# A fused transformer block on one core: second-stage constants in another buffer, last residuals loaded after them, first layer norm in pairs, gate arithmetic on GpSimd

### What does this kernel compute?

```python
x = hidden                                    # [1, 1024, 512] f32
mod = (silu(c) @ wmod).reshape(1, 6, 1, 512)  # six vectors: sa, ca, ga, sb, cb, gb
ga = (2 * (ga >= 0) - 1) * maximum(abs(ga), 0.25)      # the same for gb
h = layernorm(x) * (1 + ca) + sa
x = x + ga * attention(h)   # 4-bit weights, 32 heads, 8 key/value groups, RoPE, causal softmax
h = layernorm(x) * (1 + cb) + sb
# ffn: base = h @ W_base.T + b_base; router softmax, top 2 of 8 experts;
#      experts = ((h A) * combine) B * 2
x = x + gb * (base + experts)
```

### What was edited?

Six things are changed, and the scheduler's favours with them.

- The first layer norm handles two tiles for each variance and each power on GpSimd. Tiles 0 to 3 are normalised by one VectorE instruction each, with no shift; tiles 4 to 7 by ScalarE, their shift by VectorE in pairs.
- `gate_sign` moves from VectorE (five instructions) to GpSimd (six).
- The first projections wait for the low part of the weights only before the third of their three passes.
- The first weight codes are loaded ahead of the last two pieces of `mod`.
- The second stage's constants (`lora_w`, `bias_row`, `rank`, `spread`) lie in `prob_02` in place of `prob_64`, `mix_all` in `prob_64`; they are loaded after the transposes of tile 2 in place of tile 4, and ahead of the last two residuals.
- `SETTLE`, `PREFERENCE`, `LEAD` and all favours of the scheduler have new values, and some task costs; the order on every engine follows from these.

```diff
-        work.add(*(("dve", 0.3) if n else ("pool", 0.45)), "variance", t, n, [("aggregate", t, n, 0)])
...
+        elif i % 2:
+            work.add("pool", 0.28, "variance", t // 2, n, [("aggregate", t, n, 0)])
+            work.add("pool", 0.75, "deviation", t // 2, n, [("variance", t // 2, n, 0)])
+            if t >= ST // 2:
+                work.add("dve", 0.17, "shift", t // 2, n, [("deviation", t // 2, n, 0)])
+            for j in (t - 1, t):
+                if t < ST // 2:
+                    work.add("dve", 0.48, "normed", j, n, [("deviation", t // 2, n, 0)])
+                else:
+                    work.add("act", 0.75, "normed", j, n, [("shift", t // 2, n, 0)])
...
-    table.add("dve", 2.2, "gate_sign", 0, 0, [("columns", 2, KT - 1, 0)])
+    table.add("pool", 3.2, "gate_sign", 0, 0, [("columns", 2, KT - 1, 0)])
...
-                  + [("mix_add", ORDER[i - 4], 0, 0)] * (i >= 4))
+                  + [("mix_add", ORDER[i - 4], 0, 0)] * (i >= 4) + [("low_ffn", 1, 0, 0), ("turn", 2, 2, 0)] * (i >= 6))
...
-NEAR, LATE, SETTLE = 0.45, 0.085, 26.4
-PREFERENCE, LEAD = 3.4, 31.9
+NEAR, LATE, SETTLE = 0.45, 0.085, 37.3
+PREFERENCE, LEAD = 5.7, 1
...
-        lora_w, bias_row = prob_64[:, 0:512], prob_64[:, 512:1024]
+        lora_w, bias_row = prob_02[:, 0:512], prob_02[:, 512:1024]
...
-        mix_all = prob_02[:, 0:1024]
+        mix_all = prob_64[:, 2560:3584]
...
             for c in range(KT):
+                if c == KT // 2:
+                    first_codes(0)
                 mod_piece(0, c)
-            first_codes(0)
...
-            for i in range(4, ST):
+            for i in (4, 5):
...
-            sp.wait_ge(pt_filled, bank_t(LAST, 4, 4))
+            sp.wait_ge(pt_filled, bank_t(LAST, 2, 2))
             for dst, src in ((lora_w, lora_b), (bias_row, ffn_b.to_broadcast([P, H])), (rank, rank_t), (spread, spread_t)):
                 sp.dma_start(dst, src).then_inc(ffn_loaded, 16)
+            for i in (6, 7):
+                sp.wait_ge(mixed, i - 3)
+                residual(i)
...
+            def normed(t):
+                dve.wait_ge(ln_rstd, deviations_of(t // 2, 0))
+                dve.tensor_scalar(x_in[:, t, :], x_in[:, t, :], stats[:, t, 0:1], stats[:, t, 3:4],
+                                  ALU.subtract, ALU.mult).then_inc(ln_normed_a, 1)
...
-                    pe.wait_ge(*((w_first_lo_a, j + 1) if low_on_pool(j) else (w_first_lo_b, j - 1)))
+                    pe.wait_ge(w_first_hi, j + 1)
...
+                pe.matmul(dst, w_hi[:, kt, cols], h_hi[:, kt, tokens_], start=kt == 0, stop=False)
+                pe.matmul(dst, w_hi[:, kt, cols], h_lo[:, kt, tokens_], start=False, stop=False)
+                if kt == 0:
+                    pe.wait_ge(*((w_first_lo_a, j + 1) if low_on_pool(j) else (w_first_lo_b, j - 1)))
+                mm = pe.matmul(dst, w_first_lo[kt // 2][:, kt % 2, cols], h_hi[:, kt, tokens_], start=False, stop=kt == KT - 1)
```

More of the change, by code:

```diff
@@ L201 @@
             "low_ffn": "codes_o"}
-LOAD, LOADED = 5.0, ("codes_o", "scales", "codes", "gate_ffn", "weigh")
+LOAD, LOADED = 5.0, ("codes_o", "scales", "codes", "gate_ffn", "weigh", "gate_lora", "bias_gate")
 DEPTH = 2
@@ L212, in layernorm_tasks @@
         work.add("dve", 0.15, "aggregate", t, n, [("stats", t, n, 0)])
-        work.add(*(("dve", 0.3) if n else ("pool", 0.45)), "variance", t, n, [("aggregate", t, n, 0)])
-        work.add("pool", 0.65, "deviation", t, n, [("variance", t, n, 0)])
-        work.add("act", 0.2, "shift", t, n, [("deviation", t, n, 0)])
-        work.add("act", 0.6, "normed", t, n, [("shift", t, n, 0)] + [("turn", 5, 5, 0)] * n)
+        if n:
+            work.add("dve", 0.3, "variance", t, n, [("aggregate", t, n, 0)])
+            work.add("pool", 0.65, "deviation", t, n, [("variance", t, n, 0)])
+            work.add("act", 0.33, "shift", t, n, [("deviation", t, n, 0)])
+            work.add("act", 0.72, "normed", t, n, [("shift", t, n, 0), ("turn", 5, 5, 0)])
+        elif i % 2:
[8 more added lines that the diff above has]
+                    work.add("act", 0.75, "normed", j, n, [("shift", t // 2, n, 0)])
 def second_layernorm_tasks(work):
@@ L229, in second_layernorm_tasks @@
     work["affine", ORDER[0], 1][2].append(("codes_o", REP - 1, 0, 0))
-X_ARRIVAL, MOD_ARRIVAL = (6.4, 7.9, 9.4, 10.9), 12.2
-CODES_ARRIVAL, ROPE_ARRIVAL, CONSTANTS = (17.2, 18.4, 22.2, 23.4, 24.6, 26.0), 21.0, 27.0
+X_ARRIVAL, MOD_ARRIVAL = (5.5, 6.9, 8.4, 9.9), (10.8, 12.1, 14.9, 16.2)
+CODES_ARRIVAL, ROPE_ARRIVAL, CONSTANTS = (14.0, 18.4, 22.2, 23.4, 24.6, 26.0), 21.0, 27.0
 def first_layernorm_tasks(work):
@@ L286, in program_tasks @@
     for c in range(KT):
-        table.add("dve", 1.9, "columns", 0, c, [("silu_copy", 0, 0, 0)], MOD_ARRIVAL + 1.3 * c)
+        table.add("dve", 1.6, "columns", 0, c, [("silu_copy", 0, 0, 0)], MOD_ARRIVAL[c])
         table.add("dve", 1.5, "columns", 2, c, [("silu_rows", 1, 0, 0), ("columns", 0, c, 0)], 28.0 + 1.3 * c)
@@ L294, in program_tasks @@
             table.add("dve", 0.68, "w_scaled", j, part, [("w_low", 0, 0, 0)] * (j == PROJ - 1), CODES_ARRIVAL[j])
-        table.add("act", 0.54, "w_high", j, 0, [("w_scaled", j, 1, 0)])
-        table.add(*(("pool", 1.1) if low_on_pool(j) else ("dve", 1.3)), "w_low", j, 0, [("w_high", j, 0, 0)])
+        table.add("act", 0.6, "w_high", j, 0, [("w_scaled", j, 1, 0)])
+        table.add(*(("pool", 1.8) if low_on_pool(j) else ("dve", 1.3)), "w_low", j, 0, [("w_high", j, 0, 0)])
     more(0, table)
@@ L357, in program_tasks @@
         table.add("pool", 1.27, "gate_ffn", kt, 0, [("turn_v", 1, 0, 0), ("gate_copy", 0, 0, 0), ("codes_o", 1, 0, 0)] + [("low_ffn", kt - 2, 0, 0)] * (kt >= 2)
-                  + [("mix_add", ORDER[3], 0, 0)] * (kt >= 2))
+                  + [("mix_add", ORDER[1], 0, 0)] * (kt >= 2))
         table.add("act", 0.75, "high_ffn", kt, 0, [("gate_ffn", kt, 0, 0)])
@@ L368, in program_tasks @@
     table.add("act", 0.5, "gate_copy", 0, 0, [("gate_rows", 0, 0, 0), ("rot_low", 3, 1, 0)])
-    table.add("pool", 1.27, "gate_lora", 0, 0, [("turn", 4, 4, 0), ("low_ffn", 1, 0, 0), ("gate_copy", 0, 0, 0)])
+    table.add("pool", 1.27, "gate_lora", 0, 0, [("turn", 2, 2, 0), ("low_ffn", 1, 0, 0), ("gate_copy", 0, 0, 0)])
     table.add("act", 0.53, "b_high", 0, 0, [("exp", *UNITS[-1], 0), ("gate_lora", 0, 0, 0)])
     table.add("pool", 1.3, "b_low", 0, 0, [("b_high", 0, 0, 0)])
-    table.add("pool", 1.3, "bias_gate", 0, 0, [("turn", 4, 4, 0), ("low_ffn", 1, 0, 0), ("gate_copy", 0, 0, 0)])
+    table.add("pool", 1.3, "bias_gate", 0, 0, [("turn", 2, 2, 0), ("low_ffn", 1, 0, 0), ("gate_copy", 0, 0, 0)])
     for t in ORDER:
@@ L380, in program_tasks @@
             table.add("pe", 0.172 * n, "router", c, kt, h + free + [("low_ffn", KT - 1, 0, 0)])
-        table.add("act", 0.12 + 0.12 * n, "logits_copy", c, 0, [("router", c, KT - 1, 0)])
+        table.add("act", 0.12 + 0.12 * n, "logits_copy", c, 0, [("router", c, KT - 1, 0)] + [("turn", 4, 4, 0)] * (i == 0))
         table.add("pe", 0.1 * n, "logits_turn", c, 0, [("logits_copy", c, 0, 0)])
@@ L446 @@
-TILE_FAVOUR = {"acc_turn/0": 4.1, "acc_turn/3": -3.6, "acc_turn/4": 10.8, "acc_turn/5": -9.3, "acc_turn/6": -17.7,
[9 rows of a table removed]
+NEAR, LATE, SETTLE = 0.45, 0.085, 37.3
+PREFERENCE, LEAD = 5.7, 1
+FAVOUR = {"add": -8.2, "codes": 19.3, "codes_o": 17.8, "combine": 0.5, "ctx_low": 12.4, "first_part": 6.2, "high_o":
+          3.8, "low": 2.5, "low_o": 4.2, "out": 2.1, "output": -5.3, "project": -1.4, "rot_high": -6.9, "rot_low":
+          1.1, "rotate": -18, "scale_o": 1.4, "scores": -0.7, "turn": 1.6}
+FIRST_FAVOUR = {"add": 1.2, "codes_o": 8.9, "constants": 0.3, "ctx_high": 6, "ctx_low": 14.1, "deviation": -6.4,
+                "exp": -2.6, "gate_sign": -1, "gather": 20.5, "high_o": 7.5, "inverse": 1.3, "norm": 14.5, "output":
+                8.8, "project": 2.1, "rot_high": -19.5, "rot_low": 0.5, "rot_sum": -3.1, "rotate": 30.1, "scale_o":
+                -8.2, "scales": 24.1, "scores": 8.7, "shift": 5.3, "silu": 16, "silu_copy": 14.3, "silu_rows": -10.9,
+                "sum": -7.4, "swap": -2, "turn": -1.7, "turn_rest": -1.3, "turn_v": 4.5, "turn_x": -8.1, "v_high":
+                -1.4, "v_low": -1.1, "values": -0.8, "w_high": 11.2, "w_low": -0.8, "w_scaled": -4.8, "weigh": -0.5,
+                "x_full": -0.7, "x_high": -0.5}
@@ new lines @@
+LAST_FAVOUR = {"acc_turn": 1.8, "add": 23.4, "affine": 3.4, "aggregate": 5.4, "b_low": -16.2, "bias": -7.5,
+               "bias_gate": -11.9, "codes": 10.5, "codes_o": -5.5, "ctx_high": 2, "ctx_low": 23.3, "dense": -1.4,
+               "early": 2.4, "experts": -11.9, "final": -10, "first_part": 4.1, "gate_copy": 5.4, "gate_ffn": -25,
+               "gate_lora": 17.9, "h_high": -20.2, "high": 1.8, "high_o": -7.1, "inverse": 27.4, "logits_copy": -2.3,
+               "logits_turn": -6.7, "lora": -5.5, "low": 6.8, "low_ffn": 11.7, "low_o": -10.9, "max": 32.5, "mix_add":
```

(121 more changed lines are left out.)

### What does the profiler show before the change?

One profiled execution on the slowest core, in us unless ns is written; L12 is line 12 of the kernel. 1 busy time (PEld: TensorE's weight loads), 2 busy tenths in 40 slices (PEclk: granted clock), 3 DMA queues, 4 the chain that ended last, 5 costly groups with the idle time before them and its releaser, 6 DMA issues.

```text
span 962.1 us, 17693 instructions
## 1 busy us (share of the span) xinstructions
PE 929.6 (97%) x5406; PEld 801.0 (83%) x5406; DVE 873.0 (91%) x2147; ACT 750.7 (78%) x1577; POOL 763.7 (79%) x745
## 2 busy tenths in 40 slices
PE   4988999999999999999999999999999999999998
PEld 3766888898888988898888988898888988997776
DVE  5997999999989999899989999999998999888874
ACT  6667898788977887788887897788878887788641
POOL 4877789767996889868996889878996799667830
PEclk9999999999999999999999999999999999999999
DMA  9331100101010010101010010101010002011002
GB/s 323 123 124 52 56 1 1 56 1 39 18 35 23 22 34 18 39 2 50 7 40 18 23 35 18 39 12 45 1 45 13 23 1 67 16 62 57 25 8 81
DMA packets 20879, 39.73 MB, mean 41 GB/s; under 512 B 3241, under 2 KB 6705, under 8 KB 20785
## 3 DMA queue, kind: packets, MB, share of 16 engines
q1 hardware_dynamic: 20784, 38.60, 12.5%
HBM read 36.50 MB, written 2.10 MB: 40 GB/s over the span
## 4 chain that ended last, share of the span: by engine, by line
PE 72%; POOL 11%; DVE 8%; issue 5%; ACT 3%; DMA 0%; POOLq 0%; SPq 0%; DVEq 0%; ACTq 0%
PE ring L1780 14%; PE bank L1816 10%; PE bank L1694 6%; PE bank L1696 6%; PE bank L1695 6%; PE ring L1800 5%; PE ring L1801 5%; PE ring L1802 5%; PE bank L1839 4%; PE bank L1840 4%; POOL acc L1063 3%; POOL prob L1070 3%; POOL w_hi L1042 1%; DVE proj_f L1479 1%; POOL proj_f L1029 1%
## 5 line engine op out<-in xcount | busy, mean ns | idle before, releaser
L1070 POOL TENSOR_SCALAR prob<-prob,inv_sum 128x1024 f32<-128x1024 f32 (+7 forms) x256 | 192.5, 760 | 98.0 <-DVE inv_sum L1504 95.8
L1251 ACT ACTIVATE prob<-prob,neg_max 128x1024 f32<-128x1024 f32 (+7 forms) x256 | 198.1, 778 | 60.3 <-DVE neg_max L1545 58.2
L1552 DVE TENSOR_TENSOR pt_lo<-bank,pt_hi 128x512 fp32r<-128x512 f32 x288 | 196.7, 683 | 19.2 <-ACT pt_hi L1123 18.5
L1123 ACT ACTIVATE pt_hi<-bank 128x512 fp32r<-128x512 f32 x288 | 171.7, 598 | 38.7 <-PE bank L1696 32.7
L1816 PE MATMUL bank<-ident,prob 128*128 128x128 f32 x1152 | 171.8, 273 | 3.0 <-DVE pt_lo L1552 2.4
L1816 PEld LDWEIGHTS bank<-ident,prob 128*128 128x128 f32 x1152 | 140.0, 140 | 31.7 <-DVE pt_lo L1552 5.6
L1780 PE MATMUL ring<-h_hi,w_hi 128*128 128x512 f32 x336 | 138.6, 412 | 2.6 <-POOL w_hi L1042 1.4
L1800 PE MATMUL ring<-k_hi,q_hi 128*128 128x512 f32 (+5 forms) x384 | 137.2, 357 | 4.0 <-DVE neg_max L1545 3.7
L1545 DVE CUSTOM_DVE_ANT_0 prob<-ring,mask 128x512 f32<-128x512 f32 (+5 forms) x256 | 135.2, 530 | 3.4 <-PE ring L1802 3.0
L1839 PE MATMUL bank<-ctx_hi,wo_codes 128*128 128x256 f32 x512 | 133.9, 288 | 3.5 <-ACT part_b L1285 3.0
L1780 PE MATMUL ring<-h_lo,w_hi 128*128 128x512 f32 x336 | 132.3, 394 | 0.0
(11 more groups left out here) (207 smaller groups left out, 2177.5 us busy)
## 6 DMA issues: line engine op xcount, KB each, us to landing
w_int<-in_qkv_w SPq DMA_DIRECT2D x28, 384.0 KB, 3.0
w_int<-in_o_w SPq DMA_DIRECT2D x32, 256.0 KB, 2.6
acc<-in_mod_t SPq DMA_DIRECT2D x12, 512.0 KB, 6.5
prob<-in_hid SPq DMA_DIRECT2D x4, 512.0 KB, 5.1
out_x<-acc SPq DMA_DIRECT2D x8, 256.0 KB, 2.0
prob<-in_first_s SPq DMA_DIRECT2D x5, 256.0 KB, 9.0
cos_s<-in_hid SPq DMA_DIRECT2D x4, 256.0 KB, 3.9
sin_s<-in_hid SPq DMA_DIRECT2D x4, 256.0 KB, 3.1
```

The lines of the kernel that those rows point to most:

```text
L1070: ins = pool.tensor_scalar(probs(t, g), probs(t, g), inv_sum[:, u:u + 1], 1.0, ALU.mult, ALU.mult)
L1123: act.activation(dst, src, ACT.Copy).then_inc(done, 1)
L1251: ins = act.activation(probs(t, h + i), probs(t, h + i), ACT.Exp, bias=neg_max[:, u:u + 1], scale=-1.0, accum_out=row_sum[:, u:u + 1])
L1552: dve.tensor_tensor(pt_lo[:, u, :], pt_ps[u][:, :], f32(pt_hi[:, u, :]), ALU.subtract).then_inc(pt_lo_done, 1)
```

### How fast was the old version?

| | before |
|---|---|
| time, median of 3 runs | 964.35 us (964.18 to 966.64) |
| profiled execution, its own time | 963.85 us |
| its span in the trace | 962.1 us |
| TensorE (PE) busy | 929.6 us, 97% |
| VectorE (DVE) busy | 873.0 us, 91% |
| ScalarE (ACT) busy | 750.7 us, 78% |
| GpSimd (POOL) busy | 763.7 us, 79% |
| chain that ended last | PE 72%, POOL 11%, DVE 8%, issue 5%, ACT 3% |

### What did the forecast say?

TensorE, busy for 929.6 of 962.1 us, was taken to set the end, so only its waits could be saved. The sum 5 + 3 + 0.5 - 1 = 7.5 us gave 956.9 us, between 951.0 and 964.0.

### Faster or slower?

The kernel now needs 0.52% less time.

The changed kernel takes 959.78 us (median of 5 runs, 959.29 to 961.48) beside 964.37 us (964.18 to 966.64) for the kernel before on the same chip: ratio 0.9948, with a 95% interval of 0.9936 to 0.9961. It is 4.6 us faster, not 7.5. The profiled execution took 959.78 us, its span is 958.0 us (962.1 before).

What follows compares the result with a forecast made beforehand.

Steps and rivals of the forecast that it cites:

- The middle: Reordered middle groups: little can be won and some can be lost, counted as 1 us off the gain.
- The gates: Gate arithmetic moved from VectorE to GpSimd: TensorE's 3.3 us wait and 1.7 us at half clock fall away, 5 us.
- The opening: TensorE's early waits for normalised tiles (7.3 us) and low part of first weights (3.4 us): 3 of 10.7 us saved.
- The last stage: TensorE idles 6.7 of 83 us there, partly the final store; earlier constants were counted as 0.5 us saved.
- The rival: New order costs each of eight groups 1.5 us in TensorE waits, 12 us in all; near 968 us; slower had chance 0.09.

### Why was the prediction right on the side and wrong on the place?

The gain is in the order of the middle groups, each counted from its first product of transposed probabilities with V to the next group's. With that order alone put back, and every edit and constant of the change kept, the six groups behind the opening took 635.65 us in place of 630.97 for the same matmuls, 4.7 us more, and the kernel took 965.9 us against 964.8 before: the gain of 4.6 us is gone. This is shown. The rest of the way from 959.8 to 965.9 us is not the middle's: in the profiled execution of that kernel, which took 968.2 us, the opening was 5 us longer and the end 1.3 us shorter, both in the order of the change.

Beside the kernel before the six groups are 6.6 us shorter, but there they hold eleven matmuls more. At equal work, an estimate, the change won about 4.6 us in the six groups and 0.7 us in the opening, and lost 1.1 us in the end. So 956.9 us lay near the measured 959.8 us by luck: 8 us booked for the gates and the opening came to some 0.7 us in the profiled executions (about 2.5 us won behind the projections of group 0, 1.8 lost up to them), and the stage booked as a loss of 1 us brought the gain.

**The middle, counted as a loss of 1 us.** The step said that little can be won there, and named no row for it. In three middle groups with equal work TensorE took 319.65 us before and 316.92 us after, 0.9 us less a group, and 2.6 us of its time was idle before, 0.3 us after. The output products waited 1.7 us for ScalarE to empty their bank, about 0.6 us in every group, and projections 0.9 us for their codes; both waits stood in the trace of the kernel before. The new order parts these pairs. That leaves 0.4 of the 2.7 us that were never idle in the profile. In one such group TensorE changes between scores, projections, transposes, products with V and output products 178 times before and 170 after, and fewer changes would fit, but that was not tested by itself.

**The gates, counted as 5 us (3.3 of wait and 1.7 of half clock).** The wait was real and was read rightly; that nothing else ends just behind it was not asked. With only the gates moved, into idle time of GpSimd, and all orders kept, the kernel gains 1.7 us by its ratio of 0.9982 (0.997 to 0.9995), 0.8 us by the medians. In place of the one wait of 3.3 us come short waits for the maxima, 1.6 us in all, and 1.9 us for weight codes on GpSimd, which has its own chain there: low part of q, codes, normalisation, weighing. Half clock came back too, for 3.4 us from 77.7 us on. Moved instead to just ahead of those codes, the gates made the kernel slower, 967.4 us. In the change TensorE waits 2.8 us for GpSimd's last low part of q, which stands there behind a normalisation and codes, and 1.3 us for the normalisation behind the gates. From the last projections of group 0 to its first product with V the change took 19.6 us in place of 21.0 (63.52 to 83.12 against 61.74 to 82.73), about 2.5 us less at equal work: half of the 5 us, in one execution of each and with the other edits in it.

**The opening, counted as 3 us of 10.7 us of waits for normalised tiles and for the low part of the first weights.** Up to the last projection it gave none: the first projection begins at 25.00 us against 25.12, and the last pass over `h_lo` among those of group 0 1.8 us later, 63.52 against 61.74. (One execution of each: another kernel with the same opening order needed 5 us more for the opening.) The last tile is turned 1.2 us earlier, at 20.49 us against 21.71, as forecast. But the fourth tile, on which the high part of the first half of h depends, is now normalised on VectorE at 16.28 us, behind columns of `mod`, and ScalarE begins that high part's input at 18.03 us in place of 15.63. The weight codes, moved ahead, are then scaled on VectorE at 22.80 us, behind low parts of h, and this took 1.49 us where the same form of instruction takes 0.42 us elsewhere; so the high part of the weights began at 24.32 us, not 22.49. What each of these steps costs was read from the timelines and not tested alone. TensorE ran at half clock until 33.07 us, but that was not the bound: with half clock cut to 3.4 us by extra transposes the projections of group 0 took 38.3 us from first to last in place of 38.5, and the kernel took 960.3 us.

**The last stage, counted as 0.5 us won.** (The window that gave 6.7 us of idle time ended 0.9 us behind the span's end, so 5.8 us were idle.) It lost: from group 6 on the stretch takes 243.9 us against 241.8, about 1.1 us more at equal work. TensorE waits 1.9 us in one piece for the low part of the LoRA rows, and its last six matmuls run at half clock. With the middle order put back, that wait was there as well, the half clock was not, and the stretch took 242.6 us with the same matmuls. So some 1.3 us, the whole of the loss at equal work, go with the clock of that execution. What the moved constants bring by themselves was not measured.

**The rival, a worse order on every engine, 968 us,** did not come true here, but it named what was at stake. The edits with the earlier favours took 993.6 us, the earlier code with the new favours 983.6 us. The scheduler's constants fit one task table; neither half of the change can be judged by undoing the other.

### What carries over to other kernels?

When a diff changes costs, predecessors or favours of a list scheduler, the order of every engine is a part of the change, and a busy share of 99% still hides waits of half a microsecond that recur in each group: count them, times the groups, before calling the middle neutral. Where two orders are compared by windows, compare the number of matmuls in them too: eleven of them made 2 us here. To judge one edit in such a kernel, freeze the order and move one task; to judge the order, transplant it. Before booking a long wait as saved, look for what each engine has queued right behind it, since the wait for the next operand often ends only a little earlier.

### What did the runs show of the hardware?

Three of the gate instructions on 8 columns took 1.2 us each on VectorE, and 0.20 to 0.25 us on GpSimd after. The timelines of VectorE and of GpSimd in the kernel before:

```profile
62.81 1.22 DVE L1460 TENSOR_SCALAR small<-small 128x8 f32<-128x8 f32 x1
64.06 1.20 DVE L1461 TENSOR_TENSOR small<-mod_col,small 128x8 f32<-128x8 f32 x1
65.30 1.19 DVE L1462 SCALAR_TENSOR_TENSOR mod_col<-small 128x8 f32<-128x8 f32 x1
```
```profile
61.45 2.56 POOL L978 TENSOR_TENSOR acc<-acc,prob 128x512 f32<-128x512 f32 x2
63.97 1.27 POOL L1029 TENSOR_TENSOR proj_f<-proj_f,rot_b 128x512 f32<-128x512 f32 x1
65.20 2.49 POOL L1018 TENSOR_TENSOR q_lo<-proj_f,q_hi 128x512 fp32r<-128x512 f32 x2
```

The first ends at 64.03 us, as GpSimd's second weighing ends at 64.01; the second at 65.26, as the rotary sum ends at 65.24. A short VectorE instruction here lasts as long as the GpSimd one beside it. So 5.5 us of gate arithmetic seem to have been mostly waiting, and the long codes instruction of the opening (1.49 us from 22.80 us, beside a low part of h on GpSimd from 22.37 to 24.01) fits the same. The Trainium skill, "SBUF — State Buffer", section "Who interferes with whom", says that VectorE and GpSimd share a pair of ports as an exclusive lock, that a VectorE instruction with two inputs in SBUF contends with a GpSimd instruction that reads SBUF, and that one in a two-port mode leaves the pair to whoever issues first, for the whole instruction, while the other blocks fully; the ends above agree.

What the clock does behind a wait differed between executions. The changed kernel, the one with extra transposes and the one with the middle order put back all wait 2.8 us for the last low part of q, with the same order behind it. After that wait the first stayed at full clock (1.00 from 33.07 to 951.25 us), the second stood at half clock for 3.4 us and the third for 10.2 us, though TensorE was busy for 9.58 us of them:

```profile
72.42:75.84 3.42, 3.14 (x9) 2.60 (x10) 1.07 (x4) 0.05 (x1) 3.42 (x4) 0.50 0.28 107
```
```profile
73.00:83.24 10.24, 9.58 (x30) 8.34 (x31) 4.27 (x19) 5.20 (x17) 9.49 (x14) 0.50 0.25 77
```

So the 1.7 us that the prediction booked as lost to half clock behind TensorE's wait of 3.3 us are what that one execution lost, and no fixed price of such a wait.
